# A last expert product in a free bank, seven products summed on GpSimd, sums by halves, and three smaller moves in a six-stage decoder

**Profiler page.** How to read it: one execution, slowest core, us unless ns; L and a number is a source line. 1 busy time by engine, 2 the same in 40 slices (tenths; PEclk the granted TensorE clock), 3 DMA queues, 4 the chain that set the end, 5 groups by cost and what they waited for, 6 DMA issues and landing times. The chain is left out here.

```text
span 281.1 us, 4741 instructions; the slowest of 8 cores (277.6 to 281.1 us)
## 1 busy us (share of the span) xinstructions
PE 249.7 (89%) x1676; PEld 173.9 (62%) x1676; DVE 206.7 (74%) x389; ACT 153.7 (55%) x297; POOL 118.6 (42%) x120
## 2 busy tenths in 40 slices
PE   7979999978777788999979999899989979999992
PEld 4665979766543245765766776678856666534461
DVE  0555787768589859756866999999978976556754
ACT  2435656553458357824659895998004663554420
POOL 9022232312358356232413687998723222221431
PEclk9997999999999999999998999999999999999998
DMA  6998100000000000000002806000000000000001
GB/s 158 308 310 300 25 0 3 0 2 0 0 1 2 0 0 1 2 2 2 2 0 27 286 12 263 38 0 3 1 0 0 2 0 2 2 1 0 0 0 37
DMA packets 5894, 12.63 MB, mean 45 GB/s; under 512 B 1744, under 2 KB 3440, under 8 KB 5744
## 3 DMA queue, kind: packets, MB, share of 16 engines
q1 hardware_dynamic: 5728, 12.08, 13.6%
q10 hardware_dynamic: 144, 0.26, 0.3%
HBM read 11.73 MB, written 0.29 MB: 43 GB/s over the span
## 5 line engine op out<-in xcount | busy, mean ns | idle before, releaser
L1559 POOL TENSOR_TENSOR m_state<-m_state,m_c_wide 128x512 f32<-128x512 f32 x30 | 37.2, 1275 | 8.5 <-DMA m_c_wide<-m_c_scratch 6.4
L1888 DVE TENSOR_TENSOR_SCAN m_state<-m_decay,psum 128x1024 f32<-128x1024 f32 x16 | 36.2, 2281 | 1.2
L259 POOL TENSOR_TENSOR probs<-probs,row_inv 128x512 f32<-128x512 f32 x16 | 16.5, 1044 | 47.8 <-DVE row_inv L497 47.8
L1702 PE MATMUL psum<-m_state,w_constants 128*128 128x256 f32 x128 | 30.9, 383 | 0.7 <-DVE m_state L1559 0.4
L66 PE MATMUL psum<-zeros 128*128 128x512 bf16 x99 | 27.0, 397 | 3.1 <-POOL zeros L251 1.3
L101 POOL TENSOR_TENSOR rstd<-var_eps,minus_half 128x1 f32<-128x1 f32 (+1 forms) x18 | 11.0, 610 | 42.1 <-DVE var_eps L94 42.0
L1702 PEld LDWEIGHTS psum<-m_state,w_constants 128*128 128x128 f32 x128 | 23.1, 190 | 5.3 <-POOL m_state L1559 1.5
L1791 ACT ACTIVATE m_decay<-m_delta,m_minus_a 128x254 f32<-128x254 f32 (+1 forms) x56 | 24.7, 524 | 1.3 <-DVE m_state L1888 1.3
L419 ACT ACTIVATE probs<-probs 128x512 f32<-128x512 f32 x16 | 10.1, 630 | 19.8 <-DVE probs L488 19.7
L486 DVE TENSOR_REDUCE row_max<-psum 128x4 f32<-128x512 f32 x16 | 11.1, 691 | 11.7 <-PE psum L298 8.6
L1044 ACT ACTIVATE x_probsT<-psum 77x512 f32<-77x512 f32 x32 | 17.1, 588 | 3.7 <-PE psum L941 3.7
(11 more groups left out here) (280 smaller groups left out, 598.3 us busy)
## 6 DMA issues: line engine op xcount, KB each, us to landing
m_c_wide<-m_c_scratch SPq DMA_DIRECT2D x8, 512.0 KB, 7.4
w_gated<-in_gated SPq DMA_DIRECT2D x1, 1936.0 KB, 20.5
w_mamba<-in_mamba SPq DMA_DIRECT2D x1, 1013.0 KB, 15.1
w_cross<-in_cross SPq DMA_DIRECT2D x1, 519.5 KB, 8.7
w_experts<-in_experts SPq DMA_DIRECT2D x1, 516.0 KB, 13.0
w_queries<-in_queries SPq DMA_DIRECT2D x2, 256.0 KB, 4.4
w_values<-in_values SPq DMA_DIRECT2D x1, 512.0 KB, 6.9
w_a_out<-in_a_out SPq DMA_DIRECT2D x1, 512.0 KB, 9.4
```

The costliest lines, as they stand in the source:

```text
L259: pool.tensor_tensor(probs[:, q % 4, :, :], probs[:, q % 4, :, :], row_inv[:, q % 4, :].unsqueeze(2).broadcast_to([P, 4, P]), ALU.mult).th ...
L1559: engine.tensor_tensor(part, part, rows, ALU.mult).then_inc(done, 1)
L1702: last = pe.matmul(sum_of(h, unit.block), c.w["ident"], columns, start=False, stop=(k > LAST - 2 * TD and half == 1 and i == len(some) - 1 ...
L1888: dve.tensor_tensor_scan(state[:, k % R, :], decay[:, k % R, :], drive_banks(k), 0.0, ALU.mult, ALU.add).then_inc(scanned, 1)
```

**Timings so far.**

- time, median of 3 runs: 283.79 us (282.77 to 296.09)
- the profiled execution's own time: 282.9 us
- its span on the slowest core (core 7): 281.1 us (cores: 277.6 to 281.1)
- PE busy: 249.7 us, 89%
- DVE busy: 206.7 us, 74%
- ACT / POOL busy: 153.7 / 118.6 us
- granted TensorE clock, mean of core 7: 0.983

**Reference program.**

```python
def _L0_attn_ref(x, w_q, w_k, w_v, w_o):            # causal attention, 16 heads of 64
    ...
def _L0_xattn_ref(query, key, value, ...):          # 16 heads of 8, 77 keys
    qk = jnp.einsum('bhqd,bhkd->bhqk', Q, K)        # scores; a temperature per head comes from their statistics
    ...
def _L1_attn_ref(...):                              # Mamba: 256 channels, 16 states
    def step(h, inp):
        h = dA_t * h + dBu_t
        y = jnp.einsum('bdn,bn->bd', h, c_t)
    ...
def _L1_ffn_ref(x, gate_w, w1, b1, w2, b2, w3, b3, sw1, sw2, sw3):
    ...
    for e in range(E):                              # 8 experts, all of them for all tokens, masked
        mask = (idx == e).astype(x.dtype)
        h = jax.nn.silu(jnp.einsum('tkd,hd->tkh', xs, w1[e]) + b1[e])
        x2 = jnp.einsum('tkh,dh->tkd', h, w2[e]) + b2[e]
        x3 = jnp.einsum('tkd,hd->tkh', xs, w3[e]) + b3[e]
        y = y + jnp.sum(x2 * x3 * mask[:, :, None], axis=1)
    z = jax.nn.silu(xt @ sw1.T) * (xt @ sw2.T) @ sw3.T
    return (y + z).reshape(B, S, D)
x = _layernorm(x + sublayer(x))                     # six times: attn, xattn, ffn, Mamba, xattn, ffn
```

**Change tried.** Last stage: the last outer product goes to `h_bank[1]`, and is issued ahead of x and the shared experts of the second half; GpSimd adds seven products; the last sums run sequence half by half, the last expert's product ahead of the sum. Mamba: the last scan is two instructions, and GpSimd multiplies the first half by C. First cross-attention: each score matmul contracts over the 32 rows of its four heads; ten matmuls on zeros (`keep_warm`) are added between the last of these scores, and three at the start of the kernel.

```diff
@@ causal_attention
-        keep_warm(c, pe, outT_bank, 7)
+        keep_warm(c, pe, outT_bank, 10)
...
+def rows_of(q):
+    return slice(q * HC * XD, (q + 1) * HC * XD)
@@ FirstScores.scores
-            h = half * XH // 2 + q * HC
-            last = pe.matmul(self.score_banks(j, half)[:, q, :, :], self.qT[:, j * P:(j + 1) * P], c.keys[:, j, h:h + HC, :],
+            h, rows = half * XH // 2 + q * HC, rows_of(half * NC // 2 + q)
+            last = pe.matmul(self.score_banks(j, half)[:, q, :, :], self.qT[rows, j * P:(j + 1) * P], c.keys[rows, j, h:h + HC, :],
                              start=True, stop=True)
@@ cross_attention, tempered
+            keep_warm(c, pe, bank(6), 6)
             first.turn(pe, B - 1)
+            keep_warm(c, pe, bank(6), 2)
             first.scores(pe, B - 2, 1)
             first.query(pe, B - 1)
+            keep_warm(c, pe, bank(6), 2)
@@ mamba
+        pool.wait_ge(scanned, U)
+        pool.wait_ge(c_loaded[3], 32)
+        read_unit(pool, LAST, read_done, halves=range(1))
...
-            dve.tensor_tensor_scan(state[:, k % R, :], decay[:, k % R, :], drive_banks(k), 0.0,
-                                   ALU.mult, ALU.add).then_inc(scanned, 1)
+            for some in (slice(0, 2 * W),) if k < LAST else (slice(0, W), slice(W, 2 * W)):
+                dve.tensor_tensor_scan(state[:, k % R, some], decay[:, k % R, some], drive_banks(k)[:, some], 0.0,
+                                       ALU.mult, ALU.add).then_inc(scanned, 1)
...
-        dve.wait_ge(scanned, U)
+        dve.wait_ge(scanned, U + 1)
         dve.wait_ge(c_loaded[3], 32)
-        read_unit(dve, LAST, last_read_done)
+        read_unit(dve, LAST, last_read_done, halves=range(1, 2))
@@ gated_experts
-    SUMMED = E - 2
+    SUMMED = E - 1
-    out_bank = [bank(0)] * (E - 1) + [bank(1)]
+    out_bank = [bank(0)] * (E - 1) + [h_bank[1]]
...
-            elif e == E - 1:
-                pe.wait_ge(masked, E - 1)
...
-        def accumulate_experts():
-
-            for e in range(SUMMED - 1, E):
-                if e < SUMMED:
-                    pe.wait_ge(added, SUMMED - 1)
-                    source = expert_sum[:, e % 2, :]
-                else:
-                    pe.wait_ge(product_done, e + 1)
-                    source = product[:, e % 2, :]
-                for j in range(B):
-                    last = pe.matmul(y_of(j), source[:, j * P:(j + 1) * P], c.w["ident"], start=False,
-                                     stop=(e == E - 1 and j + 1 in (B // 2, B)))
-                    if e == E - 1:
-                        last.then_inc(y_done, 1)
+        def accumulate_experts(half):
+            pe.wait_ge(product_done, E)
+            for j in HALVES[half]:
+                pe.matmul(y_of(j), product[:, (E - 1) % 2, j * P:(j + 1) * P], c.w["ident"], start=False, stop=False)
+            pe.wait_ge(added, SUMMED - 1)
+            for j in HALVES[half]:
+                pe.matmul(y_of(j), expert_sum[:, (SUMMED - 1) % 2, j * P:(j + 1) * P], c.w["ident"], start=False,
+                          stop=(j == HALVES[half][-1])).then_inc(y_done, 1)
...
+        outer(E - 1)
         start_y(1)
         for s in range(NSH):
             accumulate_shared(s, 1)
-        outer(E - 1)
-        accumulate_experts()
+        for half in range(2):
+            accumulate_experts(half)
```

More of the change, by code:

```diff
@@ L1550, in y_of, with read_unit @@
         return bank((6, 7, 2, 3)[j])[:, 0:P]
-    def read_unit(engine, k, done):
+    def read_unit(engine, k, done, halves=range(2)):
         unit = UNITS[k]
-        for half in range(2):
+        for half in halves:
             some = unit.half_states(half)
@@ L1692, in sum_states @@
             for half in range(2):
-                if k < LAST:
+                if k < LAST or half == 0:
                     pe.wait_ge(read_done, 2 * k + half + 1)
                 else:
-                    pe.wait_ge(last_read_done, half + 1)
+                    pe.wait_ge(last_read_done, 1)
                 some = unit.half_states(half)
@@ L1716, in project_out @@
             else:
-                pe.wait_ge(scanned, U)
+                pe.wait_ge(scanned, U + 1)
             for j in sequences:
```

**Estimate beforehand.** TensorE was taken to bound the experts' end, and mostly VectorE the work beside the scores. Gains of 1.3 (experts), 0.5 (Mamba) and 0.7 (scores) sum to 2.5 us, giving 281.2 us, range 278.9 to 283.7.

**After the run.** New time over old: 1.0437, so slower.

The median of six runs is 296.32 us (295.32 to 297.64), against 285.77 us for six runs of the kernel before (282.77 to 298.33). The ratio is 1.0437, 95% interval 1.0332 to 1.0542: slower. It isn't the quotient of the two medians (1.037), because it takes the means of those executions alone that count as fast: three of six after (297.64, 297.62 and 295.66 us) and four of six before (282.77 to 286.64 us). But in all six executions of the changed kernel, these three included, at least one pair of neighbouring cores ran at a mean granted clock of 0.88 to 0.90. The kernel before was over 296 us in two of six.

The account below looks back on a forecast made before the run.

Parts of the forecast that it names:

- the clock as a rival: TensorE's clock, granted at 0.60 after idling, has 6 us more of this: some 4 us lost, 285.5 us; no own chance.
- Experts' end: Last stage: the first half needs less work, so VectorE's statistics start near 273.9 instead of 275.23 us; 1.3 gained.
- closing matmuls of the first half: Experts' end: the first half waits for 8 instead of 20 closing instructions on TensorE, about 0.9 us.
- GpSimd's seventh addition: Experts' end: starts with VectorE's seventh product at 272.05 us, takes 1.27, ends near 273.3; TensorE's wait is short.
- Mamba's end: Split last scan: first half ready near 202.7 us, read by GpSimd by 204.0, TensorE free about 204.1; about 0.5 gained.
- Scores over 32 rows: First cross-attention: score matmuls on different rows overlap, each pair about 0.5 us less; 0.5 to 1 counts, 0.7 summed.
- Zero matmuls at the start: Kernel start: three more of 0.43 us delay the first projection a microsecond; later weight waits take up nearly all.

**Why the prediction was wrong about the time and near on the parts.**

The main cause of the measured 296.32 us is TensorE's granted clock. In every one of the six executions measured, pairs of neighbouring cores had a mean granted clock of 0.88 to 0.90. In the profiled one four cores stood at 0.81 of full speed from 11 to 14 us after the start until 172 to 174 us; they took 291.8 to 295.8 us and the other four 276.4 to 277.7. The same kernel, unaltered, measured again on a chip where 9 of 10 executions kept the clock, took 280.77 us against 282.99 for the kernel before (ratio 0.9934, interval 0.9897 to 0.997).

**The forecast of 281.2 us.** The step that failed is that the change would be measured at the kernel's usual clock, with the clock as a rival that costs 4 us. The rival was thought of as a short stretch at 0.60 after TensorE had stood idle, for 285.5 us (281.2 and the 4 us make 285.2). What came was of another kind: the fall began on a TensorE that was mostly busy in the first 11 us (8.89 us on core 0, 9.55 on core 4) and lasted some 160 us. Core 0 ended 19 us behind core 7, which kept its clock: 17 us were lost in the stretch, and 2 more in Mamba right after it, for a reason that no run shows. The times of before held the warning: one of the first three runs was 296.09 us, and the forecast passed over it.

**The parts, on cores that kept their clock.** They came out near the forecast. Each is read from one core's trace before and after.

- Experts' end: 1.3 us forecast, 1.06 us measured (5.31 to 4.25 us from the last but one outer product to VectorE's statistics). The closing matmuls of the first half of the sequences took 1.2 us instead of 0.9, mostly because TensorE waited for GpSimd's seventh addition, which had ended as forecast, 1.3 us after VectorE gave it the product. The mechanism held. The term was oversized by a quarter.
- Mamba's end: 0.5 us forecast, 0.46 us measured, by the split of the scan that lets GpSimd multiply the first half while VectorE scans the second.
- Scores over 32 rows: two such matmuls on different rows overlap, as forecast. The group takes 0.79 us instead of 1.20 to 1.30. The first reciprocal of the temperature stage starts at 93.8 to 94.4 us (medians over the cores of one execution in each of five runs with these scores) against 94.4 to 94.7 us (four runs with 128 rows), so about 0.5 us of the 0.7 counted. The cores of one execution differ by more than that among themselves (93.2 to 95.8 us in one), so this half microsecond is the least certain of the parts.
- Zero matmuls at the start: next to no cost was forecast, and none was found. The kernel before with ten instead of seven measured 0.9996 and 0.9998 times before, on two chips.

The sum of the parts is 0.5 + 0.46 + 1.06 = 2.0 us; forecast were 2.5, and the whole change gained 2.2 us by the medians where pairs rarely fell. On a third chip, with the 4 of 13 executions that kept their clock, the ratio was 0.9965, interval 0.9923 to 1.0006, so there the gain is less sure.

**What brings the fall.** A pair of cores counts as fallen here when its mean granted clock is under 0.95. The three zero matmuls aren't needed for it: with them and without them 9 of 13 and 8 of 14 executions on one chip had a fallen pair. The 32-row scores aren't needed: the changed kernel with its scores contracted over 128 rows, as before, had one in 7 of 8, on two chips. And the change isn't: on that third chip the kernel before had 7 of 23, while on the two others it had none in 18 and none in 29. So whether falls come at all goes with the chip or the hour, and those were not told apart; which chip the first six executions ran on isn't on record. Whether the change makes them more frequent where they come stays open. The counts lean that way in all four measurements (in the first, a fallen pair in 6 of 6 executions against 2 of 6 over 296 us, where only times are on record; in the last, 17 of 27 against 7 of 23). Against it stands that between 11 and 14 us, when the fall begins in the two executions whose trace caught one, only the number of zero matmuls differs between the kernels. With seven zeros the changed kernel is the same program as the kernel before until its first scores near 60 us, and it still had fallen pairs in 8 of 14 executions, though no trace caught one of those. Nor does TensorE's work before the fall tell the cores apart: in the changed kernel the fallen cores were busy for 8.89 to 9.68 us of the first 11 and the others for 7.86 to 8.63, but with the scores over 128 rows it was 7.93 to 9.62 and 8.42 to 9.29. No run showed a mechanism.

**What to carry to other kernels.**

When a kernel on eight cores comes out some per cent slower, look first at the spans and granted clocks of all cores: a difference of 19 us between cores with the same program does not come from the program. Judge the parts on a core that kept its clock, repeat the unaltered kernel on another chip before undoing any part, and count the disturbed executions of both kernels. A run of before that lies far above its neighbours belongs in the forecast, with its own chance.

**What the runs showed of the hardware that was not expected.**

- The granted clock has a third value beside the full and the half: 0.81, so 1.95 GHz of 2.4. A bf16 matmul of 512 columns takes 0.44 us in it and 0.38 us at full clock. The Trainium skill, page TensorE: Matmul & The Clock Gate, Part 1, tells of a peak-current limiter that passes 13 of 16 clock pulses (81.2%), for the whole die, while a dense load lasts. The ratio agrees with the 0.81 here. The reach doesn't: cores 0 and 1 had a mean of 0.89 with their stretch at 0.81, while cores 2 and 3 of the same die stayed at 0.98 to 0.99. The end was not that of the load either: core 0 was back at 1.00 from 176 us on, where TensorE was busy for 92.39 of the next 100 us.
- It falls on pairs of neighbouring cores (0 and 1, 2 and 3, 4 and 5, 6 and 7), one to three of the four in one execution, and those pairs differ from one execution to the next. Neither is the length fixed: in two executions (312.21 and 314.89 us) a pair had a mean of 0.81 to 0.82 over its whole 310 to 313 us, and in another (303.98 us) a pair had 0.93 to 0.94.
- Inside the long stretch the clock fell further, to the half: 0.50 on core 0 from 77 to 80 us.
- Matmuls on zeros make the first real ones faster on most cores, and the delay they bring is about paid back. The first projection takes 2.04 us in the median with seven zeros (24 cores of three runs, 1.13 to 2.05) and 1.13 us with ten (56 cores of seven runs, 1.05 to 2.05); the matmul on the causal mask that follows the projections starts at 9.24 and 9.27 us. An example is core 0. With seven zeros it issues its first projection at 4.95 us and the second at 6.66; with ten zeros at 5.97 and 6.94 us:

```profile
1.32 3.17 PE L66 MATMUL psum<-zeros 128*128 128x512 bf16 x7 [1.32 <-POOL zeros L251]
4.95 1.88 PE L281 MATMUL psum<-xT_all,w_queries 128*128 128x128 f32 x8 [0.46 <-issue]
6.66 1.06 PE L281 MATMUL psum<-xT_all,w_keys 128*128 128x128 f32 x8
```

```profile
1.31 4.25 PE L66 MATMUL psum<-zeros 128*128 128x512 bf16 x10 [1.31 <-POOL zeros L251]
5.97 1.13 PE L281 MATMUL psum<-xT_all,w_queries 128*128 128x128 f32 x8 [0.41 <-issue]
6.94 1.06 PE L281 MATMUL psum<-xT_all,w_keys 128*128 128x128 f32 x8
```

The first is the changed kernel with seven, the second the changed kernel itself; the projection takes 1.88 and 1.13 us. It is not so on every core: the kernel before with ten had 1.80 us on core 0.
